# A partial sum that moves from VectorE to TensorE for two more heads

### Which function is being tuned?

```python
# x, ctx: (16, 256, 512) f32; 32 heads of 8 channels; L = 512
kv  = einsum('bhil,bhjl->bijhl', ctx_heads, ctx_heads)   # products of channel pairs
y   = irfft(rfft(kv, 2L) * rfft(ssm_kernel, 2L))[..., :L] + kv * D
out = einsum('bijhl,bhil->bjhl', y, layernorm(x)_heads)  # a sum over i: 8 terms
x   = x + tanh(g_xattn) * out
gate, up = split(layernorm(x) @ w_gu.T)                  # w_gu, w_down: FP4, unpacked
y   = (silu(gate) * up) @ w_down.T
x   = x + tanh(g_ffn) * y / rms(y)
```

### Which lines change?

Heads 2 and 3 also take the identity matmuls.

```diff
-EARLY = 2
+EARLY = 4
```

### What did one profiled run look like?

The page is one execution under the profiler, slowest core; times in us unless marked ns, Lnnn a source line. Parts: engine busy times, 40 slices in busy tenths (PEclk is TensorE's granted clock), DMA queues, the critical chain, the costliest instruction groups (busy, mean ns, idle before and its releaser), DMA issues.

```text
span 982.3 us, 14685 instructions
## 1 busy us (share of the span) xinstructions
PE 879.5 (90%) x5218; PEld 516.2 (53%) x5218; DVE 627.6 (64%) x1233; ACT 668.9 (68%) x1188; POOL 512.9 (52%) x584
## 2 busy tenths in 40 slices
PE   3856767899899899999999999999999999999997
PEld 2744545666555555555555555555555555543343
DVE  7886978777766775676675666666767766621110
ACT  3236747777777877777777877777777777677840
POOL 6445527666655655555665665555566665222221
PEclk9978879999999999999999999999999999999999
DMA  5105011111101111111111101111111100000001
GB/s 170 34 12 103 18 33 33 33 45 48 44 30 41 33 36 41 44 44 44 43 44 44 36 24 33 40 44 44 43 43 44 44 22 12 12 11 11 22 11 43
DMA packets 25976, 38.18 MB, mean 39 GB/s; under 512 B 3312, under 2 KB 13168, under 8 KB 25776
## 3 DMA queue, kind: packets, MB, share of 16 engines
q1 hardware_dynamic: 24896, 35.06, 12.7%
q10 hardware_dynamic: 1008, 2.20, 0.7%
HBM read 28.76 MB, written 8.49 MB: 38 GB/s over the span
## 4 chain that ended last, share of the span: by engine, by line
PE 72%; DVE 11%; ACT 10%; issue 4%; POOL 3%; DMA 1%; ACTq 0%; POOLq 0%; DVEq 0%
PE conv L492 19%; PE gate_up L513 13%; PE gate_up L515 12%; PE y_sum L543 6%; PE y_sum L542 6%; PE y_sum L541 6%; ACT pair_hi L640 3%; PE turn_a L438 3%; ACT gate_up L672 2%; PE turn_b L438 2%; DVE o_cols L929 2%; ACT q_rows L617 2%; DVE z L910 1%; DVE z L913 1%; POOL pair L777 1%
## 5 line engine op out<-in xcount | busy, mean ns | idle before, releaser
L672 ACT ACTIVATE gate_up<-gate_up,step_scale 128x512 f32<-128x512 f32 (+1 forms) x594 | 356.6, 616 | 180.5 <-PE gate_up L515 178.9
L513 PE MATMUL gate_up<-xn_cols,w_gu 128*128 128x512 f16 (+1 forms) x792 | 283.1, 360 | 44.1 <-ACT gate_up L672 24.6
L515 PE MATMUL gate_up<-xn_cols,w_gu 128*128 128x512 f16 (+1 forms) x792 | 282.1, 359 | 0.0
L492 PE MATMUL conv<-pair_hi,t_in 128*128 128x288 f16 x1232 | 256.6, 291 | 15.4 <-DVE z L918 11.5
L777 POOL TENSOR_TENSOR pair<-c_cols 128x1024 f32<-128x1024 f32 x64 | 144.1, 2251 | 101.1 <-ACT c_cols L624 101.0
L929 DVE TENSOR_REDUCE o_cols<-z 128x128 f32<-128x1280 f32 x120 | 178.1, 1484 | 5.1
L492 PEld LDWEIGHTS conv<-pair_hi,t_in 128*128 128x128 f16 x1232 | 121.1, 99 | 88.7 <-DVE z L918 21.6
L962 DVE SCALAR_TENSOR_TENSOR silu_g<-gate_up,step_scale,silu_g 128x512 f32<-128x512 f32 (+1 forms) x99 | 68.1, 688 | 146.5 <-PE gate_up L515 146.4
L785 POOL TENSOR_TENSOR pair_lo<-pair,pair_hi 128x1152 f16<-128x1152 f32 x64 | 151.9, 2389 | 0.2 <-ACT pair_hi L640 0.2
L513 PEld LDWEIGHTS gate_up<-xn_cols,w_gu 128*128 128x128 f16 x792 | 77.9, 98 | 134.7 <-ACT gate_up L672 61.2
L910 DVE TENSOR_TENSOR z<-conv,q_cols 128x512 f32<-128x512 f32 x124 | 85.4, 689 | 91.4 <-PE conv L492 91.0
(11 more groups left out here) (141 smaller groups left out, 1183.9 us busy)
## 6 DMA issues: line engine op xcount, KB each, us to landing
c_in<-ctx SPq DMA_DIRECT2D x64, 128.0 KB
t_in<-toeplitz_taps SPq DMA_DIRECT2D x32, 256.0 KB, 3.2
out<-x SPq DMA_DIRECT2D x64, 128.0 KB
x_in<-x SPq DMA_DIRECT2D x62, 128.0 KB
h_odd<-dn_rows SPq DMA_DIRECT2D x4, 320.0 KB, 7.2
packed_gu<-gu_packed ACTq DMA_DIRECT2D x1, 1152.0 KB, 6.8
h_even<-dn_packed ACTq DMA_DIRECT2D x1, 384.0 KB, 7.3
x_in<-x ACTq DMA_DIRECT2D x2, 128.0 KB
```

Source lines behind the costliest of these rows:

```text
L492: mm = pe.matmul(conv_home(head, n)[:, half, 0:PAIRS], w, m[:, head % 2, 2 * b + half, :], start=(b == 0 and part == 0 and m is pair_hi), ...
L513: pe.matmul(bank, w, xn_cols[:, g % 2, 0, k, columns(g)], start=(k == 0), stop=False, skip_group_check=(k > 0))
L515: mm = pe.matmul(bank, w, xn_cols[:, g % 2, 1, k, columns(g)], start=False, stop=True, skip_group_check=(k > 0))
L672: act.activation(bank, bank, ACT.Copy, scale=step_scale[:, k, up * IC + u:up * IC + u + 1]).then_inc(step_scaled, 1)
```

### How fast was the old version?

| what | before |
|---|---|
| median of 3 | 984.9 us (984.12 to 985.11) |
| the profiled execution's own time | 984.12 us |
| its span | 982.3 us |
| TensorE busy | 879.5 us (90%) |
| VectorE busy | 627.6 us (64%) |
| ScalarE busy | 668.9 us (68%) |
| GpSimd busy | 512.9 us (52%) |

### What was expected?

No engine alone bounds heads 2 and 3 (about 76 to 133 us); TensorE and VectorE take turns. Gathers +16.4 us, about 8 us filling TensorE's waits, about 4 us back from VectorE: roughly +4 us, 989 us, range 980 to 997.

### Faster or slower?

The edit cost 0.73% of the run time.

| what | before | after |
|---|---|---|
| median | 984.91 us (982.55 to 985.32, 10 runs) | 991.37 us (988.49 to 995.9, 10 runs) |
| ratio | | 1.0073, 95% interval 1.0052 to 1.0092 |
| span of the profiled execution | 982.3 us | 991.1 us |

The account below looks back on a forecast made before the run.

Parts of the forecast that it names:

- The price of a gather: TensorE, heads 2 and 3: each added gather costs 2.05 us, 16.4 us for eight, more where the clock is low.
- The place in the loop: Heads 2 and 3: each gather lies in the loop from convolution to products to convolution; the reduction ran beside it.
- The idle time that takes part of it: From 75 to 150 us TensorE idles 21.0 us; about 8 us of the gathers fills its waits for other engines.
- VectorE's relief: Eight reductions, 11.9 us, leave VectorE; about 4 us come back, mostly beside the unpacking of the down weights.
- the step that a gain of this stretch stays until the end: After heads 2 and 3 TensorE is nearly full, so gains or losses in its order stay until the end.
- The rival of the forecast: VectorE, 92.8% busy from 100 to 125 us, holds the stretch; about 980 us; chance 0.27 for faster by over 0.2%.
- The forecast's own remark that the clock may rise: The fuller TensorE may be granted its full clock for longer; no separate size, counted in the width of the range.

### Why was the prediction right, and where its steps were off?

The forecast was 989 us (980 to 997), most likely slower; the kernel took 991.37 us against 984.91, ratio 1.0073 (1.0052 to 1.0092).

**The main cause.** A gather is nine identity matmuls on TensorE that sum one block, and a head has four blocks. The four gathers of head 2, the first of the two heads changed, cost the 6 us. With the gathers of head 2 alone the kernel took 990.93 us against 984.87 (ratio 1.0061), with those of head 3 alone 984.97 us (ratio 0.9999). In the stretch of head 2, from its first products to those of head 3, TensorE was busy 19.02 of 24.27 us before the change and VectorE 16.31. With the gathers TensorE was busy 8.70 us longer there and its idle time of 5.25 us shrank by only 1.22 us, so that stretch grew to 31.75 us. With one matmul of nine left in each gather it was 25.30 us. Half of the growth (3.74 of 7.48 us) lies in head 2's first block, where TensorE's granted clock was 0.57; the three blocks at full clock grew by 1.67, 0.85 and 1.22 us. How much the clock adds to the loss was not separated. The page "Perfetto Trace Analysis" of the Trainium skill, section "Optimization Strategy", says that a kernel can have several regimes with a different most-contended engine in each; the trace agrees by busy time: TensorE leads in head 2 (78% against VectorE's 67%), and VectorE in head 3 (84% against TensorE's 68%).

**The price of a gather** was put at 2.05 us, 16.4 us for eight. Six of them had a timeline entry of 2.28 us; the next matmul started 2.11 to 2.13 us after the gather did, close to this; two took 4.18 and 3.61 us, at granted clocks of 0.50 and 0.61. The forecast had named this ("more where the clock is low").

**The place in the loop** was given as what makes the gathers costly: each stands ahead of the next convolution and waits for the same products. This step failed. With the first three gathers of each head moved behind the next convolution the kernel took 991.97 us (ratio 1.0072), no better, and head 2's stretch was 32.75 us long, with TensorE busy for 28.70 us of it. TensorE's fixed program still held one gather more per block in a stretch where it had little idle time. That this, and not the place, is what counts was tried with one other placement only.

**The idle time that takes part of it** was put at about 8 us over the whole of 75 to 150 us, with no difference made between the two heads. With the gathers alone and VectorE's sums kept, the kernel was 9.9 us slower (995.43 against 985.5), so 6.5 of 16.4 us were absorbed: near in size, wrong in place. Head 2's stretch grew by 7.6 us in that run, and head 3's, which ends with the unpacking of the down weights, by 1.4 us. Four gathers are 8.2 us at the forecast's price: with the sums gone too, head 2's alone cost 6.1 us, head 3's alone 0.1 us. The idle time and the relief were both put too high and the hand-over was left out, all three to the low side; that the forecast still came as near as +4 us to +6.5, with the cost shared out over both heads, is in part luck.

**VectorE's relief** was put at 4 us. With the sums of heads 2 and 3 shrunk to a copy of one column the kernel gained 1.7 us (983.82 against 985.5, ratio 0.9983, interval 0.9967 to 0.9998). This term was put more than twice too high. It was right that most of the gain lies beside the unpacking of the down weights: that stretch became 2.74 us shorter, head 2's 1.04 us. The two are 3.8 us together, near the forecast's 4; as far as one profile of each kernel shows it, what failed is the step that a gain of this stretch stays until the end.

**The hand-over** had no term. With one matmul of nine left in each gather the kernel took 986.15 us, 2.3 us more than with the relief alone; that is the way through TensorE and ScalarE's eight copies with a ninth of the matmuls, and it is uncertain by about 2 us. The gathers' 9.9 us less the relief's 1.7 give 8.2 us and not 6.5, but the 9.9 may be 7.1 to 13.1 and the 1.7 may be 0.2 to 3.3, so whether the two halves simply add is not shown.

**The rival of the forecast**, that VectorE holds the whole stretch, the gathers fall into TensorE's waits, a busier TensorE keeps its full clock and the kernel falls to 980 us, fits head 3 only: there VectorE was busy for 84% of the stretch, TensorE's idle time fell from 14.57 to 11.29 us and its granted clock rose from 0.81 to 0.96. Even there it brought no gain in the time: 984.97 us against 984.87 with head 3 alone. The forecast's own remark that the clock may rise came true in head 3, and not in head 2 (0.91 to 0.88).

### What carries over to other kernels?

Before work is moved from one engine to another, split the time by stages of the program and not by equal windows: here two adjacent heads with the same change differed by 6 us. Where TensorE was 78% busy in its stage, four gathers of 8.2 us at full clock cost 6.1 us, and putting them behind the next convolution did not make them cheaper; where it was 68% busy, they cost nothing that can be measured. The engine relieved gave back far less than it was relieved of, 1.7 us for eight sums of 1.486 us. Price the two halves separately: the relief alone was worth 1.7 us, and the added work alone cost 9.9 us.

### What did the runs show of the hardware?

In head 3's stretch the granted clock rose from 0.81 to 0.96 with the change, and to 0.98 with head 3's gathers alone. Without gathers in that stretch it was 0.85 (the sums taken from VectorE, nothing given to TensorE) and 0.86 (gathers in head 2 alone). At the higher clock the same matmuls take less time. TensorE's groups from 100.47 to 145.55 us before (count, busy us, mean ns of one, idle time ahead of the engine):

```profile
L513 PE MATMUL gate_up<-xn_cols,w_gu 128*128 128x256 f16 x47 | 14.1, 314 | 11.3 <-DVE silu_g L962 6.7 <-ACT gate_up L672 4.4
L492 PE MATMUL conv<-pair_hi,t_in 128*128 128x288 f16 x48 | 12.7, 354 | 2.1 <-DVE z L918 2.1
L492 PE MATMUL conv<-pair_lo,t_in 128*128 128x288 f16 x24 | 6.3, 355 | 0.0
```

and from 110.56 to 155.03 us after:

```profile
L513 PE MATMUL gate_up<-xn_cols,w_gu 128*128 128x256 f16 x47 | 11.9, 274 | 5.7 <-DVE silu_g L962 3.1 <-ACT gate_up L672 2.2
L469 PE MATMUL y_sum<-z,ident 128*128 128x128 f32 x72 | 10.4, 304 | 3.2 <-DVE z L918 3.2
L492 PE MATMUL conv<-pair_hi,t_in 128*128 128x288 f16 x48 | 9.8, 286 | 2.5 <-DVE z L918 2.5
L492 PE MATMUL conv<-pair_lo,t_in 128*128 128x288 f16 x24 | 4.9, 286 | 0.0
```

The convolution matmuls fell from 354 to 286 ns each, the gate/up matmuls from 314 to 274 ns, and 10.4 us of gathers raised TensorE's busy time by 2.67 us only (30.51 to 33.18). Before, TensorE waited 11.1 us of this stretch for VectorE's step of h (the product of the gate and up parts) and for ScalarE's rescaling (6.7 and 4.4 us); after, 5.3 us, and the clock stayed higher. The page "TensorE: Matmul & The Clock Gate" of the Trainium skill, section "What's actually happening", gives two levels, 1.2 and 2.4 GHz, with the higher one granted for activity; the trace agrees in direction, and its granted clock of 0.50 in the first gather, behind 4.81 us of idle time, is the lower level. So in head 3 the busy time of TensorE before the change, at a clock of 0.81, overstated how much work it had, and the added work partly paid for itself. In head 2 it did not: the granted clock went from 0.91 to 0.88.
